# Folding the feed-forward weights: butterflies on VectorE and one product per result

### What does this kernel compute?

```python
HIDDEN, INTER, SCALE = 256, 1024, 64.0
def _L0_ffn_ref(input, SU_ug, SU_dp, Wscale_ug, Wscale_dp, W_up, W_gate, W_down):
    n = SU_ug.shape[0]
    x = input.reshape(-1, n)
    x = fwht(x * SU_ug) / SCALE
    x_up = x @ W_up.T * (Wscale_ug[:INTER] * SCALE)
    x_gate = x @ W_gate.T * (Wscale_ug[INTER:] * SCALE)
    x = jax.nn.silu(x_gate) * x_up
    x = fwht(x * SU_dp) / SCALE
    x = x @ W_down.T * (Wscale_dp * SCALE)
    return x.reshape(input.shape)
...
    x = x + _L0_attn_a_ref(...)
    x = x + _L0_ffn_ref(_layernorm(x, axis=-1), ...)
    x = x + _L0_attn_b_ref(...)
    x = x + _L0_ffn_ref(_layernorm(x, axis=-1), ...)
...
```

### What was edited?

The loads go out on two queues, SyncE's and ScalarE's, the down weights first on SyncE's, with a semaphore each for the down weights, the up and gate weights, the Hadamard matrix and the scales. The signs between feature tiles are worked out on VectorE: three stages of sums and differences over the 8 down tiles (128 x 1024 elements an operation, between two buffers), and one sum and one difference for each of four column pieces of the up and gate weights. TensorE then has one product for each 512 columns of result, 12 in all, in four PSUM banks, the down weights first. VectorE scales the results. `Steps` is the helper that counts VectorE's operations on a semaphore and awaits them.

```diff
--- before.py
+++ after.py
@@ -737,59 +737,99 @@
 
 
 
+
     KI = INTER // P
+    QU = 4
     with ExitStack() as ctx:
         sb, pb, sem, start = allocators(nc, ctx, "fold")
         raw_ug = sb("raw_ug", [P, KD, 2 * INTER], F32)
-        raw_dn = sb("raw_dn", [P, KI, D], F32)
+        sum_ug = sb("sum_ug", [P, KD, 2 * INTER], F32)
+        raw_dn = [sb(f"raw_dn{i}", [P, KI, D], F32) for i in range(2)]
         had = sb("had", [P, 4, P], F32)
         su_u = sb("su_u", [P, KD], F32)
         su_d = sb("su_d", [P, KI], F32)
         sc_u = sb("sc_u", [P, 2 * INTER], F32)
         sc_d = sb("sc_d", [P, D], F32)
-        ps = [pb(f"ps{i}", [P, 512], F32) for i in range(2)]
-        landed, folded, scaled = sem("landed"), sem("folded"), sem("scaled")
+        ps = [pb(f"ps{i}", [P, 512], F32) for i in range(4)]
+        dn_in, ug_in, had_in, scales_in = sem("dn_in"), sem("ug_in"), sem("had_in"), sem("scales_in")
+        dve, dn_ready, ug_ready = sem("dve"), sem("dn_ready"), sem("ug_ready")
+        folded, scaled = sem("folded"), sem("scaled")
         block = start()
-        NLOAD = 7
-
-        jobs = []
-        for a1 in range(KD):
-            for c in range(4):
-                jobs.append((w_ug[:, a1, 512 * c:512 * c + 512], su_u[:, a1:a1 + 1], sc_u[:, 512 * c:512 * c + 512],
-                             [((a0 & a1) % 2, raw_ug[:, a0, 512 * c:512 * c + 512]) for a0 in range(KD)]))
-        for c1 in range(KI):
-            jobs.append((w_dn[:, c1, :], su_d[:, c1:c1 + 1], sc_d[:],
-                         [(2 + bin(c0 & c1).count("1") % 2, raw_dn[:, c0, :]) for c0 in range(KI)]))
+
+        STAGES = 3
+
+        jobs = [(w_dn[:, 2 * n:2 * n + 2, :].rearrange("p c n -> p (c n)"), [(c, D) for c in (2 * n, 2 * n + 1)]) for n in range(KI // 2)] + \
+               [(w_ug[:, a1, 512 * c:512 * c + 512], (a1, c)) for c in range(QU) for a1 in range(KD)]
 
         @block.sync
         def _(sp):
-            sp.dma_start(had[:], had_dram.rearrange("m p n -> p m n")).then_inc(landed, 16)
-            sp.dma_start(raw_ug[:], wug_dram.rearrange("(k p) n -> p k n", p=P)).then_inc(landed, 16)
-            sp.dma_start(su_u[:], su_dram).then_inc(landed, 16)
-            sp.dma_start(sc_u[:], scale_ug.partition_broadcast(P)).then_inc(landed, 16)
-            sp.dma_start(raw_dn[:], wdn_dram.rearrange("(k p) n -> p k n", p=P)).then_inc(landed, 16)
-            sp.dma_start(su_d[:], su_dp).then_inc(landed, 16)
-            sp.dma_start(sc_d[:], scale_dp.partition_broadcast(P)).then_inc(landed, 16)
+            sp.dma_start(raw_dn[0][:], wdn_dram.rearrange("(k p) n -> p k n", p=P)).then_inc(dn_in, 16)
+            sp.dma_start(raw_ug[:], wug_dram.rearrange("(k p) n -> p k n", p=P)).then_inc(ug_in, 16)
+
+        @block.scalar
+        def _(act):
+            nc.scalar.dma_start(had[:], had_dram.rearrange("m p n -> p m n")).then_inc(had_in, 16)
+            nc.scalar.dma_start(su_d[:], su_dp).then_inc(scales_in, 16)
+            nc.scalar.dma_start(sc_d[:], scale_dp.partition_broadcast(P)).then_inc(scales_in, 16)
+            nc.scalar.dma_start(su_u[:], su_dram).then_inc(scales_in, 16)
+            nc.scalar.dma_start(sc_u[:], scale_ug.partition_broadcast(P)).then_inc(scales_in, 16)
 
         @block.tensor
         def _(pe):
-            pe.wait_ge(landed, START + 16 * NLOAD)
-            for n, (dst, _, _, products) in enumerate(jobs):
-                if n >= 2:
-                    pe.wait_ge(scaled, START + n - 1)
-                width = dst.shape[-1]
-                for i, (which, moving) in enumerate(products):
-                    mm = nc.tensor.matmul(ps[n % 2][:, 0:width], had[:, which, :], moving, start=(i == 0),
-                                          stop=(i == len(products) - 1))
-                mm.then_inc(folded, 1)
+            pe.wait_ge(had_in, START + 16)
+            for n, (dst, of) in enumerate(jobs):
+                if n < KI // 2:
+                    pe.wait_ge(dn_ready, START + 2)
+                else:
+                    pe.wait_ge(ug_ready, START + 2 * (of[1] + 1))
+                if n >= 4:
+                    pe.wait_ge(scaled, START + n - 3)
+                if n < KI // 2:
+                    moving = raw_dn[STAGES % 2][:, 2 * n:2 * n + 2, :].rearrange("p c n -> p (c n)")
+                    nc.tensor.matmul(ps[n % 4][:], had[:, 2, :], moving, start=True, stop=True).then_inc(folded, 1)
+                else:
+                    a1, c = of
+                    nc.tensor.matmul(ps[n % 4][:], had[:, 0, :], sum_ug[:, a1, 512 * c:512 * c + 512], start=True, stop=True).then_inc(folded, 1)
 
         @block.vector
         def _(v):
-            v.wait_ge(landed, START + 16 * NLOAD)
-            for n, (dst, sign, scale, _) in enumerate(jobs):
+            step = Steps(v, dve)
+            step.begin(0)
+
+            def scale(n):
+                dst, of = jobs[n]
                 v.wait_ge(folded, START + n + 1)
-                nc.vector.scalar_tensor_tensor(dst, ps[n % 2][:, 0:dst.shape[-1]], sign, scale, ALU.mult, ALU.mult)\
-                  .then_inc(scaled, 1)
+                if n < KI // 2:
+                    for i, (c, w) in enumerate(of):
+                        ins = nc.vector.scalar_tensor_tensor(w_dn[:, c, :], ps[n % 4][:, w * i:w * i + w], su_d[:, c:c + 1], sc_d[:], ALU.mult, ALU.mult)
+                else:
+                    a1, c = of
+                    ins = nc.vector.scalar_tensor_tensor(dst, ps[n % 4][:], su_u[:, a1:a1 + 1], sc_u[:, 512 * c:512 * c + 512], ALU.mult, ALU.mult)
+                ins.then_inc(scaled, 1)
+
+            v.wait_ge(dn_in, START + 16)
+            for stage in range(STAGES):
+                span = 1 << stage
+                lower, upper = (raw_dn[stage % 2][:].rearrange("p (g two s) n -> p g two (s n)", two=2, s=span)[:, :, i, :] for i in range(2))
+                plus, minus = (raw_dn[(stage + 1) % 2][:].rearrange("p (g two s) n -> p g two (s n)", two=2, s=span)[:, :, i, :] for i in range(2))
+                for to, op in ((plus, ALU.add), (minus, ALU.subtract)):
+                    ins = nc.vector.tensor_tensor(to, lower, upper, op)
+                    if stage == STAGES - 1:
+                        ins.then_inc(dn_ready, 1)
+                    else:
+                        step.done(ins)
+                if stage < STAGES - 1:
+                    step.wait()
+            v.wait_ge(ug_in, START + 16)
+            for c in range(QU):
+                at = slice(512 * c, 512 * c + 512)
+                nc.vector.tensor_tensor(sum_ug[:, 0, at], raw_ug[:, 0, at], raw_ug[:, 1, at], ALU.add).then_inc(ug_ready, 1)
+                nc.vector.tensor_tensor(sum_ug[:, 1, at], raw_ug[:, 0, at], raw_ug[:, 1, at], ALU.subtract).then_inc(ug_ready, 1)
+                if c == 0:
+                    v.wait_ge(scales_in, START + 64)
+                scale(c)
+            for n in range(KI // 2, len(jobs)):
+                scale(n)
             v.wait_ge(scaled, START + len(jobs))
```

### Where does the old version spend its time?

The page is one execution under the profiler, slowest core; times in us unless marked ns, Lnnn a source line. Parts: engine busy times, 40 slices in busy tenths (PEclk is TensorE's granted clock), DMA queues, the critical chain, the costliest instruction groups (busy, mean ns, idle before and its releaser), DMA issues. The chain is left out here.

```text
span 4402.3 us, 61331 instructions
## 1 busy us (share of the span) xinstructions
PE 3291.1 (75%) x20012; PEld 2103.1 (48%) x20012; DVE 2415.8 (55%) x5424; ACT 1613.4 (37%) x3268; POOL 1254.2 (28%) x1463
## 2 busy tenths in 40 slices
PE   5888889699879999989879899950560777862352
PEld 2344444478634444468734444440550655542352
DVE  3666667232267667632267767749225666668421
ACT  1454546233235556633235555620111322320110
POOL 5324231132312212132312212100772112210474
PEclk8899999899989999989979999965775788875676
DMA  4222221100133223000033313130773000021576
GB/s 122 58 45 59 48 55 31 42 0 0 30 74 66 59 52 66 16 0 0 10 74 71 66 40 71 31 114 28 179 153 103 0 1 0 0 91 48 118 161 179
DMA packets 249569, 260.13 MB, mean 59 GB/s; under 512 B 35056, under 2 KB 224624, under 8 KB 248688
## 3 DMA queue, kind: packets, MB, share of 16 engines
q1 hardware_dynamic: 223312, 216.99, 19.8%
q0 software_dynamic: 24576, 37.77, 4.8%
q10 hardware_dynamic: 1440, 2.36, 0.4%
HBM read 168.98 MB, written 86.84 MB: 58 GB/s over the span
## 5 line engine op out<-in xcount | busy, mean ns | idle before, releaser
L681 DVE TENSOR_REDUCE attn_m<-attn_ps_a 128x1 f32<-128x512 f32 (+3 forms) x1920 | 1109.8, 629 | 347.6 <-PE attn_ps_a L523 202.3
L611 ACT ACTIVATE attn_probs<-attn_ps_s 128x512 f32<-128x512 f32 (+2 forms) x1920 | 941.6, 561 | 403.5 <-PE attn_ps_s L455 324.6
L455 PE MATMUL attn_ps_s<-attn_qs,attn_ks 99*128 99x512 bf16 (+3 forms) x2304 | 696.6, 333 | 128.5 <-ACT attn_probs L611 68.9
L523 PE MATMUL attn_ps_a<-attn_ks,attn_qs 96*128 96x512 bf16 (+3 forms) x2304 | 728.2, 337 | 21.1 <-DVE attn_m L681 13.1
L414 POOL TENSOR_SCALAR_AFFINE_SELECT attn_probs<-attn_probs 128x512 f32<-128x512 f32 x384 | 248.1, 652 | 1065.0 <-ACT attn_probs L611 1061.5
L473 PE MATMUL attn_ps_o<-attn_probs,attn_v_aug 128*32 128x512 f32 (+3 forms) x4608 | 455.7, 514 | 4.4 <-POOL attn_probs L414 4.4
L455 PEld LDWEIGHTS attn_ps_s<-attn_qs,attn_ks 99*128 99x128 bf16 x2304 | 209.3, 98 | 481.4 <-ACT attn_probs L611 185.4
L526 PE MATMUL attn_ps_a<-causal_q,ident_b 128*128 128x128 bf16 x1536 | 316.3, 225 | 0.0
L523 PEld LDWEIGHTS attn_ps_a<-attn_ks,attn_qs 96*128 96x128 bf16 x2304 | 228.0, 99 | 150.7 <-DVE attn_m L681 55.5
L884 POOL TENSOR_TENSOR mlp_mid_lo<-mlp_whole,mlp_mid_hi 128x512 fp32r<-128x512 f32 x128 | 164.2, 1288 | 393.4 <-ACT mlp_mid_hi L901 393.4
L473 PEld LDWEIGHTS attn_ps_o<-attn_probs,attn_v_aug 128*32 128x32 f32 x4608 | 122.7, 111 | 246.1 <-issue 199.9
(11 more groups left out here) (278 smaller groups left out, 6388.2 us busy)
## 6 DMA issues: line engine op xcount, KB each, us to landing
stacks<-attn_cq SPq DMA_DIRECT2D x96, 384.0 KB, 2.4
attn_qs<-stacks SPq DMA_DIRECT2D x576, 64.0 KB, 3.4
attn_ks<-stacks SPq DMA_DIRECT2D x270, 128.0 KB, 4.1
moe1e_w_gu<-in_gate_up SPq DMA_DIRECT2D x64, 192.0 KB, 3.2
moe2e_w_gu<-in_gate_up SPq DMA_DIRECT2D x64, 192.0 KB, 3.3
moe_rows<-moe_rows SPq DMA_DIRECT2D x16, 640.0 KB, 4.0
moe_sums<-moe_zeros SPq DMA_DIRECT2D x2, 4224.0 KB, 16.3
moe_sums<-x_res SPq DMA_DIRECT2D x2, 4096.0 KB, 16.0
```

The costliest lines, as they stand in the source:

```text
L455: mm = nc.tensor.matmul(bank[:, w * i:w * i + w], ks[r][0:KALL, h, 128 * kt:128 * kt + 128], qs[r][0:KALL, c, h, q0 - 512 * c:q0 - 512 * c ...
L523: mm = nc.tensor.matmul(bank[:, w * i:w * i + w], qs[r][0:KSUM, qt // 4, h, 128 * (qt % 4):128 * (qt % 4) + 128], ks[r][0:KSUM, h, k0:k0 + w],
L611: nc.scalar.activation(to, of, ACT.Exp, scale=DH ** -0.5).then_inc(p_ready, 1)
L681: nc.vector.tensor_reduce(to, of, AX.X, ALU.max, negate=False).then_inc(mine(u), 1)
```

### How long did it take before?

| | before |
|---|---|
| time, median of 3 runs | 4411.59 us (4405.36 to 4417.57) |
| profiled execution: time, span | 4404.12 us, 4402.3 us |
| mean granted TensorE clock | 0.866 |
| busy share: TensorE, VectorE, ScalarE, GpSimd | 75%, 55%, 37%, 28% |
| 809 to 824 us: TensorE busy, DMA share, rate | 0.03 us, 0.84, 307 GB/s |
| 824 to 829 us, 829 to 840 us: granted clock | 0.52, 1.00 |
| 840 to 868 us: TensorE busy, VectorE busy, granted clock | 27.98 us, 4.14 us, 1.00 |
| 868 to 889 us: TensorE busy, granted clock | 1.97 us, 0.62 |
| 889 to 895 us, 895 to 905 us: granted clock | 0.61, 1.00 |
| first product of the feed-forward layer proper | at 889.88 us |

### What happened to the run time?

The kernel now needs 0.84% less time.

| | before | after |
|---|---|---|
| time, median | 4411.10 us (6 runs, 4405.36 to 4417.57) | 4374.61 us (6 runs, 4365.23 to 4379.18) |
| profiled execution: time, span | 4404.12, 4402.3 us | 4370.81, 4369.1 us |
| mean granted TensorE clock | 0.866 | 0.865 |
| first load's issue to first cast of the feed-forward layer | 809.11 to 870.54: 61.43 us | 807.48 to 837.53: 30.05 us |
| first cast of the feed-forward layer to the store | 870.54 to 4387.9: 3517.4 us | 837.53 to 4354.8: 3517.3 us |

The ratio is 0.9916 (95% interval 0.9902 to 0.9929): 36.5 us by the medians, 31 to 43 us by the interval. In the two profiled executions the folding is 31.4 us shorter, and what lies behind it takes the same time in sum.

A forecast was written before the change was run, and what follows sets the result against it. Folding was bounded by 15 us of loads plus 44.5 us of products, afterwards by 25 us of VectorE work from about 815 to 840, saving 28.5 us: 4383 us, 8 times in 10 between 4372 and 4394.

The forecast's parts named there:

- VectorE would set the new end: In the weight folding: with 12 of 80 products left, VectorE becomes the limit, working 25 us from the down weights' landing.
- 28.5 us forecast: Shortening of the folding between first attention and first feed-forward layer: its end falls at 840 in place of 868.5.
- 7.3 us of butterflies: VectorE's sums and differences over the down tiles: six 1024-column operations at an estimated 1.22 us each.
- 5.5 of up and gate sums: VectorE's sums for the up and gate weights: eight 512-column operations at 0.69 us each.
- 9.9 of scaling: VectorE's scaling of the folded weights, taken as before the change: 6.0 and 3.9 us.
- 2 of handovers: Allowance of some 2 us for handovers within VectorE's 25 us of folding work.
- width rule: VectorE butterflies: 512 columns more cost 0.53 us, from scalings of 484 ns for 256 columns and 751 for 512.
- The start: VectorE's folding work begins when the down weights land, taken as 6 us for 1,024 KB, at about 815 us.
- 44.5 us of products: TensorE's products in the folding before the change, the larger term beside 15 us of loads in series.
- the loads would be out of the way: In the folding: up weights land by 824 at the latest, while the butterflies run until about 823.
- TensorE's 12 products hide even at half the clock: In the folding: the products left on TensorE run under VectorE's work, even at half the clock.
- The way to slower: Feed-forward layer: after a longer TensorE rest, half clock for some 85 us costs about 42 us, giving 4425; slower had 0.02.

### Why was the prediction right?

**The main cause.** Folding the weights stood alone between two stages, bounded by 15 us of loads and then 44 us of TensorE products in series. The products were the larger part: with the butterflies and the 12 products, but the old loads on one queue and one semaphore, the folding took 38.2 us in place of 61.4; with the new loads alone, and all 80 products, 54.1; with both, 30.05 us. So 23.2 us come from taking the sums over feature tiles off TensorE, 7.3 us from starting on the first load, and the two add almost wholly (30.5 of 31.4). Four PSUM banks in place of two and the new order of products came with the butterflies; their share was not measured by itself.

**That VectorE would set the new end.** The prediction let VectorE's work, begun when the down weights land, set the end of the folding. Right. VectorE works from the landing of the down weights to the last scaled tile with one wait of 1.1 us. With the eight sums of the up and gate weights worked out twice the folding took 35.2 us, 5.1 more; slack beside VectorE would have swallowed them. With the sums doubled, though, VectorE also waited 1.2 us for TensorE near the end, where TensorE's granted clock had fallen to 0.54 of full speed.

**The size: 28.5 us forecast, 31.4 measured in the folding.** The prediction added 7.3 us of butterflies, 5.5 of up and gate sums, 9.9 of scaling and 2 of handovers to 25 us of VectorE work, and it took 21.8; that is the term that was mis-sized. The butterflies were well sized: 7.3 us forecast, 7.15 measured, 1222 ns each by a width rule drawn from two scaling widths. The Trainium skill, "VectorE: DVE Perf Modes", section "The TRN2 errata — SBUF-src ops pay a fixed extra latency per instruction", has (N+151)/0.96 ns for a float32 tensor_tensor addition of N columns; by that formula an estimate for 1024 columns is 1224 ns. The trace's 1222 ns agree. Too large were the rest: 2 us of handovers, where the only wait was 1.1, and durations added as if operations stood end to end, where back to back the sums start 0.60 us apart and last 0.69. Sums and scalings together took 13.6 us and not 15.4. The scalings, which before had each waited for TensorE, ran in pairs and in one row of eight: 3.5 and 5.4 us busy in place of 3.9 and 6.0. The start erred the other way: 6.5 us after the first issue, forecast 5.9. (The prediction's 44.5 us of products before run to the end of the last scaling; the products alone took 44.0.)

**That the loads would be out of the way.** The prediction had the up and gate weights land while VectorE still worked on the butterflies. Right with little to spare. The up and gate weights landed at 820.0 us, 1.1 before the butterflies ended; the last scales landed at 822.4, where VectorE had done its first two sums and would have needed them, had TensorE's first product not come later still.

**That TensorE's 12 products hide even at half the clock.** They hid but for the 1.1 us that VectorE waited for the first, and they hid because the clock rose. The granted clock (the share of full speed that TensorE was given: 1.00 is 2.4 GHz, 0.50 is 1.2) was 0.50 from 814 to 821 us, when TensorE rested, 0.61 from 821 to 829 us, and 1.00 from then on. At the low level the 512-column records started 0.855 us apart; at that spacing all 24 records of the 12 products (two to a product) would have taken 20.5 us, from 821.3 to about 841.8. VectorE was done at 835.8. By this estimate a clock that stayed at half would have made the folding about 7 us longer, so this step of the prediction was wrong as it stood, and it is luck that it cost only 1.1 us.

**The way to slower, a lasting half clock in the feed-forward layer.** The prediction's worst case was that TensorE would rest longer ahead of that layer and its clock stay at half for 85 us, a length that no row had given, at a cost of 42 us. It did not come, and its premise failed: TensorE rests about 18.5 us between the folding and the layer's first work in both kernels. The layer's 512-column products took 0.63 us a record at first and 0.39 soon after, in both. The eleventh record started 4.14 us after the first before (894.02 against 889.88), and 4.43 us after it (861.28 against 856.85) with the change. That costs 0.3 us.

**The time: 4383 us forecast, 4374.6 measured in one series and 4380.0 in a second.** The folding of 30.05 us was the same both times, 3 us better than forecast. Beyond these 3 us the difference is of the size by which executions of one kernel scatter: two profiles of the changed kernel, both with 30.05 us of folding, differ by 11.7 us in what lies behind it. The share that may belong to the third attention layer, 3 or 4 us shorter in both, was not settled; two other kernels with the same butterflies did not show it (710.5 and 710.9 us there, 710.4 before).

### What carries over to other kernels?

A transform that factors into signs between tiles and one matrix within a tile can have its signs done as butterflies (sums and differences of pairs of tiles), where an idle engine can do them: here six operations of 1.2 us and eight of 0.7 took the place of 68 of 80 products. A stage that runs once and alone is read from its own rows, as the sum of what it waits for and what it then does; splitting the loads and cutting the work were here two separate gains that added. When the bound moves to another engine, take that engine's operations by the distance between their starts and not by their durations. And work out whether the engine that is now idle at first keeps up at the lower clock from the moment it can start, not only in sum: here it would not have.

### What was not expected of the hardware?

Independent VectorE operations overlap: two 512-column sums that last 0.69 us each start 0.60 us apart, and six 1024-column butterflies of 1222 ns take 7.15 us, not 7.33, though each stage awaits the one before.

TensorE's clock fell inside the folding: with the sums doubled TensorE had a granted clock of 1.00 from 832.0 to 838.3 us, with two waits in it (1.13 and 2.10 us), and then 0.54 from 838.3 to 841.0, which is nearly the lower level of 1.2 GHz, so that VectorE had to wait for it (0.96 and 0.21 us) at the end of the folding. With the butterflies and the old loads on one queue, where TensorE waited once for 0.84 us, the granted clock stayed at 1.00 from 835 to 844 us.
